# Half of a normalised row added to each expert result, and a last stage normalised in PSUM

### What is the reference?

```python
x = x + gnn(layernorm(x), adj, nodemask, ...)      # 5 rounds of aggregation and a GRU cell
x = x + ffn(layernorm(x), gate_w, gate_b, w1, b1, w2, b2, gamma, beta)

def ffn(x, ...):                                   # x is the normalised row
    topk_vals, topk_idx = top_k(x @ gate_w + gate_b, 2)
    topk_w = softmax(topk_vals)
    h = relu(einsum('bsh,ehf->bsef', x, w1) + b1)  # 16 experts, F = 256
    expert_out = einsum('bsef,efh->bseh', h, w2) + b2
    moe = sum(topk_w[..., None] * take(expert_out, topk_idx), axis=2)
    y = x + moe
    return (y - mean(y)) / sqrt(var(y) + 1e-5) * gamma + beta
```

### What was edited?

- The statistics of the second normalisation are scaled so that the row sent to the experts is half of the normalised row. The gate weights are doubled, b1 is halved, and the relu takes a scale of 2, so that gate and experts compute the same.
- In the expert stage VectorE adds that half row to each of a node's two results in the operation that applies the gate weight. The sum of the two results then holds the whole row.
- `result` holds the two results of a node side by side, and the eight rows of a partition's four nodes of a batch are contiguous. One DMA of 512 KB loads a batch, and TensorE adds two parts in place of three.
- VectorE adds beta to x1 in the expert stage, 16 adds of 128x512, one in every third pair of the 48 middle pairs.
- In the last stage ScalarE normalises from PSUM into PSUM, VectorE multiplies by gamma there, and the last add writes to the output's buffer. A PSUM bank is free once that add is done. The stage's loop is unrolled.

```diff
         x1 = sb("x1", [P, B * C, D])
-        norm2_all = sb("norm2_all", [P, B * C, 2])
         base_e = sb("base_e", [P, E])
...
-        y0, y1 = ([edges_all[:, (k * 4 + q) * N:(k * 4 + q + 1) * N].bitcast(FP32) for q in range(RING)] for k in range(K))
-        xf = [payload[q][:, :, :, :].rearrange("p c k r -> p (c k r)")[:, i * N:(i + 1) * N] for q in range(2) for i in range(2)]
-        x_beta = [adj_raw[0][:, q, :].rearrange("p (c d) -> p c d", c=C) for q in range(RING)]
+        y = [edges_all[:, q * K * N:(q + 1) * K * N].bitcast(FP32) for q in range(RING)]
         final = [adj_raw[1][:, q, :].rearrange("p (c d) -> p c d", c=C) for q in range(RING)]
...
                        8: ["map 0"], 9: ["map 1"], 10: ["map 2", "map 3"], 11: ["map"]}
+        BETA = (1, 4, 7, 10)
+        assert len(BETA) == RING and RING * (PAIRS // SLOTS - 2) == B
         LAST_NORM, LAST_COPY, LAST_WEIGHT = 1, {0: 0, 4: 1}, {3: 0, 7: 1}
...
-            first, turns = RING + 1, (B - 3 - (RING + 1)) // RING
-            for b in range(-3, first):
-                unit(b, b)
-            with eng.Fori(0, turns) as i:
-                for q in range(RING):
-                    unit(i * RING + (first + q), first + q)
-            for b in range(first + turns * RING, B + 2):
-                unit(b, b)
+            for b in range(-3, B + 3):
+                unit(b)
...
                 sp.wait_ge(res_sent[u], PAIRS // SLOTS * 2 * 16)
-            result_rows = result.rearrange("(k m p) d -> k p m d", k=K, p=P)
+            result_rows = result.rearrange("(b p r) d -> p b (r d)", p=P, r=C * K)
...
-            def move(b, static):
-                if static + 3 < B:
-                    q = (static + 3) % RING
-                    if static >= 1:
+            def move(b):
+                if b + 3 < B:
+                    q = (b + 3) % RING
+                    if b >= 1:
                         sp.wait_ge(y_ready, b)
-                    for k, dst in enumerate((y0[q], y1[q])):
-                        sp.dma_start(dst.rearrange("p (c d) -> p c d", c=C), result_rows[k][:, bass.ds((b + 3) * C, C), :]).then_inc(loaded_y[q], 16)
-                if static >= 2:
-                    q = (static - 2) % RING
-                    sp.wait_ge(final_ready, b - 1)
-                    sp.dma_start(out_rows[:, bass.ds((b - 2) * C, C), :], final[q]).then_inc(final_stored[q], 16)
+                    sp.dma_start(y[q].rearrange("p (a n) -> p a n", a=1), result_rows[:, bass.ds(b + 3, 1), :]).then_inc(loaded_y[q], 16)
+                if b >= 3:
+                    q = (b - 3) % RING
+                    sp.wait_ge(final_ready, b - 2)
+                    sp.dma_start(out_rows[:, bass.ds((b - 3) * C, C), :], final[q]).then_inc(final_stored[q], 16)
...
             pool.iota(base_e[:, :], [[REGION, E]], base=0, channel_multiplier=0, allow_small_or_imprecise_dtypes=True).then_inc(consts_set, 1)
-            pool.iota(dest[:, :, :], [[P, B * C], [T, K]], base=0, channel_multiplier=1).then_inc(consts_set, 1)
+            pool.iota(dest[:, :, :].rearrange("p (b c) k -> p b (c k)", c=C), [[P * C * K, B], [1, C * K]], base=0, channel_multiplier=C * K).then_inc(consts_set, 1)
...
                     pool.wait_ge(loaded_bias, 32)
+                    pool.tensor_scalar(bias_raw[:, 0:F], bias_raw[:, 0:F], 0.5, None, ALU.mult).then_inc(bias_split_hi, 1)
+                    pool.wait_ge(bias_split_hi, 1)
                     pool.tensor_copy(bias_hi[:, :], bias_raw[:, :]).then_inc(bias_split_hi, 1)
-                    pool.wait_ge(bias_split_hi, 1)
+                    pool.wait_ge(bias_split_hi, 2)
                     pool.tensor_tensor(bias_raw[:, :], bias_raw[:, :], bias_hi[:, :].bitcast(FP32), ALU.subtract).then_inc(bias_split, 1)
...
-            def norms(b, static):
-                if 0 <= static < B:
-                    rstd_of(b, norm3_ready, norm3[static % RING], power3_ready, rstd3_ready)
-                if 0 <= static + 1 < B:
-                    q = (static + 1) % RING
-                    pool.tensor_tensor(x_beta[q], x1[:, bass.ds((b + 1) * C, C), :], beta_sb[:, None, :].to_broadcast([P, C, D]), ALU.add).then_inc(x_beta_ready, 1)
+            def norms(b):
+                if 0 <= b < B:
+                    rstd_of(b, norm3_ready, norm3[b % RING], power3_ready, rstd3_ready)
...
-            def add_up(b, static):
-
-                if 0 <= static < B:
-                    q = static % RING
-                    pe.wait_ge(xf_ready, b + 1)
-                    if static >= RING:
-                        pe.wait_ge(yn_ready, b + 1 - RING)
-                    pe.matmul(ps_y[q][:, :], lhsT=ident[:, :], rhs=xf[q], start=True, stop=False)
-                    pe.wait_ge(loaded_y[q], (b - q) * (32 // RING) + 32)
-                    pe.matmul(ps_y[q][:, :], lhsT=ident[:, :], rhs=y0[q], start=False, stop=False)
-                    pe.matmul(ps_y[q][:, :], lhsT=ident[:, :], rhs=y1[q], start=False, stop=True).then_inc(y_ready, 1)
+            def add_up(b):
+
+                if 0 <= b < B:
+                    q = b % RING
+                    if b >= RING:
+                        pe.wait_ge(final_ready, b + 1 - RING)
+                    pe.wait_ge(loaded_y[q], (b - q) * (16 // RING) + 16)
+                    parts = y[q].rearrange("p (c k d) -> p k c d", c=C, k=K)
+                    pe.matmul(ps_y[q][:, :], lhsT=ident[:, :], rhs=parts[:, 0, :, :], start=True, stop=False)
+                    pe.matmul(ps_y[q][:, :], lhsT=ident[:, :], rhs=parts[:, 1, :, :], start=False, stop=True).then_inc(y_ready, 1)
...
                         act.wait_ge(hid_t_done, p - 1)
-                    act.activation(hid[q], ps_up[q][:, :].rearrange("p (j f) -> p j f", j=2), ACT.Relu).then_inc(hid_ready, 1)
+                    act.activation(hid[q], ps_up[q][:, :].rearrange("p (j f) -> p j f", j=2), ACT.Relu, scale=2.0).then_inc(hid_ready, 1)
                 if 0 <= static - 1 < PAIRS:
...
-            def norms(b, static):
-                if 0 <= static + 2 < B:
-                    q = (static + 2) % RING
-                    if static + 2 >= RING:
-                        act.wait_ge(y_ready, b + 3 - RING)
-                    for c in range(C):
-                        i = (b + 2) * C + c
-                        last = act.activation(xf[q][:, c * D:(c + 1) * D], x1[:, bass.ds(i, 1), :], ACT.Identity,
-                                              bias=norm2_all[:, bass.ds(i, 1), 0], scale=norm2_all[:, bass.ds(i, 1), 1])
-                    last.then_inc(xf_ready, 1)
-                if 0 <= static - 1 < B:
-                    q = (static - 1) % RING
+            def norms(b):
+                if 0 <= b - 1 < B:
+                    q = (b - 1) % RING
                     act.wait_ge(rstd3_ready, b)
-                    if static - 1 >= RING:
-                        act.wait_ge(final_stored[q], (b - 1 - q) * (16 // RING))
-                    normalised(lambda c: final[q][:, c, :], lambda c: ps_y[q][:, c * D:(c + 1) * D], norm3[q]).then_inc(yn_ready, 1)
+                    normalised(lambda c: ps_y[q][:, c * D:(c + 1) * D], lambda c: ps_y[q][:, c * D:(c + 1) * D], norm3[q]).then_inc(yn_ready, 1)
...
-            def moments(stat, norm, stat_ready, aggr_ready, ready, i):
+            def moments(stat, norm, stat_ready, aggr_ready, ready, i, halved):
...
                 v.tensor_scalar(norm[:, :, 0], norm[:, :, 0], -1.0, None, ALU.mult)
-                v.tensor_scalar(norm[:, :, 1], norm[:, :, 1], EPS, None, ALU.add).then_inc(ready, 1)
+                if halved:
+                    v.tensor_scalar(norm[:, :, 1], norm[:, :, 1], EPS, 4.0, ALU.add, ALU.mult).then_inc(ready, 1)
+                else:
+                    v.tensor_scalar(norm[:, :, 1], norm[:, :, 1], EPS, None, ALU.add).then_inc(ready, 1)
...
             def prep_moments(g, s):
-                moments(stat1, norm1[s], stat1_ready, aggr1_ready, norm1_ready, post_index(g, s))
+                moments(stat1, norm1[s], stat1_ready, aggr1_ready, norm1_ready, post_index(g, s), False)
...
             def post_moments(g, s):
-                moments(stat2, norm2[s], stat2_ready, aggr2_ready, norm2_ready, post_index(g, s))
+                moments(stat2, norm2[s], stat2_ready, aggr2_ready, norm2_ready, post_index(g, s), True)
...
                 v.tensor_copy(payload[s][:, :, :, D + 1].bitcast(I32), dest[:, bass.ds(i * C, C), :])
-                v.tensor_copy(norm2_all[:, bass.ds(i * C, C), :], norm2[s][:, :, :])
...
                     v.wait_ge(consts_set, CONSTS)
+                    v.tensor_scalar(gate_w_sb[:, :], gate_w_sb[:, :], 2.0, None, ALU.mult)
                 previous = before(g, k, first, last)
...
                         post_gate(G - 1, int(n), PARTS.index(name))
+                if SLOTS <= static < 2 * SLOTS and static % SLOTS in BETA:
+                    at = turn * (RING * C) + (BETA.index(static % SLOTS) - RING) * C
```

(20 more changed lines are left out.)

### What did one profiled run look like?

One profiled execution on the slowest core, in us unless ns is written; L12 is line 12 of the kernel. 1 busy time (PEld: TensorE's weight loads), 2 busy tenths in 40 slices (PEclk: granted clock), 3 DMA queues, 4 the chain that ended last, 5 costly groups with the idle time before them and its releaser, 6 DMA issues.

```text
span 918.1 us, 17888 instructions
## 1 busy us (share of the span) xinstructions
PE 828.7 (90%) x4642; PEld 675.5 (74%) x4643; DVE 745.5 (81%) x2437; ACT 547.3 (60%) x1096; POOL 521.7 (57%) x570
## 2 busy tenths in 40 slices
PE   6988999899999999999989999949979999995873
PEld 4666887687777778778768778739879999995331
DVE  5889989789799888978978988976865777774697
ACT  5665776585675676667567667535443455454584
POOL 3355328335535634823832742662878888887596
PEclk9999999999999999999999999979998999998897
DMA  9424101300300200210220100012334333320773
GB/s 294 116 70 149 58 1 37 104 0 26 113 0 20 89 30 12 81 47 3 70 67 0 35 12 1 30 43 69 91 102 115 101 100 101 91 72 24 219 224 105
DMA packets 77199, 67.09 MB, mean 73 GB/s; under 512 B 8833, under 2 KB 63021, under 8 KB 77132
## 3 DMA queue, kind: packets, MB, share of 16 engines
q1 hardware_dynamic: 68272, 49.39, 18.5%
q0 software_dynamic: 8704, 16.93, 5.2%
q10 hardware_dynamic: 156, 0.07, 0.0%
HBM read 44.07 MB, written 23.28 MB: 73 GB/s over the span
## 4 chain that ended last, share of the span: by engine, by line
PE 28%; issue 24%; POOL 21%; DVE 18%; ACT 3%; SPq 3%; DMA 2%; DVEq 0%; POOLq 0%; ACTq 0%
POOL dispatched L489 11%; POOL halves L473 6%; PE bank L797 4%; DVE d_sb L1184 3%; PE bank L576 3%; PE bank L759 2%; PE bank L578 2%; PE bank L577 2%; DVE t_sb L1179 2%; PE bank L747 2%; POOL norm L466 2%; SPq L362 2%; DVE norm L1290 2%; POOL result L552 2%; PE bank L749 1%
## 5 line engine op out<-in xcount | busy, mean ns | idle before, releaser
L473 POOL TENSOR_TENSOR halves<-h,halves 128x512 fp32r<-128x512 f32 x80 | 103.4, 1292 | 256.4 <-ACT halves L821 255.7
L489 POOL DMA_INDIRECT dispatched<-payload,slots x128 | 137.1, 1071 | 35.1 <-issue 35.1
L873 ACT ACTIVATE r_sb<-bank,bias_rz 128x512 f32<-128x512 f32 x80 | 54.8, 685 | 141.4 <-PE bank L578 141.4
L929 ACT ACTIVATE adj_raw<-bank 128x512 f32<-128x512 f32 x72 | 43.0, 598 | 107.7 <-PE bank L750 107.7
L576 PE MATMUL bank<-halves,w_hh_hi 128*128 128x512 f32 x240 | 95.6, 398 | 9.5 <-POOL halves L473 9.5
L821 ACT ACTIVATE halves<-bank 128x256 fp32r<-128x256 f32 (+1 forms) x188 | 93.0, 515 | 11.1 <-PE bank L769 8.8
L578 PE MATMUL bank<-halves,w_hh_hi 128*128 128x512 f32 x240 | 95.0, 396 | 0.0
L577 PE MATMUL bank<-halves,w_hh_lo 128*128 128x512 f32 x240 | 94.8, 395 | 0.0
L603 PE MATMUL bank<-edges_all,halves 128*128 128x512 f32 x320 | 89.9, 403 | 0.0
L606 PE MATMUL bank<-edges_all,halves 128*128 128x512 f32 x320 | 87.2, 394 | 0.4 <-DVE halves L1174 0.4
L889 ACT ACTIVATE n_sb<-t_sb,cols 128x256 f32<-128x256 f32 x160 | 72.6, 502 | 22.9 <-DVE t_sb L1179 20.3
(11 more groups left out here) (218 smaller groups left out, 2449.4 us busy)
## 6 DMA issues: line engine op xcount, KB each, us to landing
adj_raw<-in_adj SPq DMA_DIRECT2D x16, 1024.0 KB, 5.2
edges_all<-result SPq DMA_DIRECT2D x32, 256.0 KB, 3.1
adj_raw<-dispatched SPq DMA_DIRECT2D x120, 65.0 KB, 1.9
payload<-in_L_ffn_w SPq DMA_DIRECT2D x8, 512.0 KB, 3.6
out_x<-adj_raw SPq DMA_DIRECT2D x16, 256.0 KB, 2.2
dispatched<-payload,slots POOLq DMA_INDIRECT x128
h<-dispatched SPq DMA_DIRECT2D x24, 65.0 KB
dispatched<-pad SPq DMA_DIRECT2D x17, 65.0 KB
```

What stands on the lines that cost most here:

```text
L473: pool.tensor_tensor(h_lo[s], h[s][:, :], h_hi[s].bitcast(FP32), ALU.subtract).then_inc(h_lo_ready, 1)
L489: pool.indirect_dma_start(out=dispatched[:, :], out_offset=bass.IndirectOffsetOnAxis(ap=slots[s][:, c * K + k:c * K + k + 1], axis=0), in_ ...
```

### How long did it take before?

| | |
|---|---|
| time, median of 3 runs | 919.96 us (917.93 to 920.1) |
| span of the profiled execution | 918.1 us |
| its busy shares | TensorE 90%, VectorE 81%, ScalarE 60%, GpSimd 57% |
| DMA issues of the last stage | `result` 32 x 256 KB, output 16 x 256 KB |
| expert stage, 760 to 836 us: busy | TensorE 75.94, VectorE 56.43, ScalarE 37.41, GpSimd 62.08 us |
| last stage, 863 to 912 us: busy | TensorE 33.95, VectorE 48.38, ScalarE 36.62, GpSimd 45.00 us |

### What happened to the run time?

Run time went down by 0.83%.

The changed kernel takes 912.03 us (median of 4 runs, 910.01 to 913.29), the kernel before 919.54 us beside it (4 runs). The ratio is 0.9917, with a 95% interval of 0.989 to 0.9944: faster by 0.8%. The profiled executions span 918.1 us before and 909.1 us after.

A forecast was written before the change was run, and what follows sets the result against it. The prediction took a ring of waits in the last stage, through GpSimd's power and beta add and VectorE's held operation, as the bound: 919.96 - 8 (last stage) + 0.5 (expert stage), about 912.5 us, range 906.5 to 918.

The forecast's parts named there:

- The last stage was to give 8 us: Last stage, 16 batches after the experts: 15 turns, each shorter by 0.53 us, give 8 us.
- the expert stage was to cost 0.5 us: Expert stage: 16 beta adds on VectorE of about 0.68 us each, charged at 0.5 us in all.
- the ring, and not the sums: Last stage: no engine is bound by its sums; a ring of waits turns once per batch, 3.63 us.
- VectorE's held operation: Last stage, L1290: lasts 1.24 us, ending with GpSimd's beta add; falls to 0.15 us once that add is gone.
- VectorE's own part of a turn: Last stage: L1272 to L1290 plus some 0.25 us for the last two small operations, 2.65 us.
- Keeping the row in PSUM I price as even: Last stage: keeping the row in PSUM was priced as neither gain nor loss.
- the way from power to activations: Last stage: power's start to the end of ScalarE's four activations, 3.2 us, with some 0.3 us of hand-overs.
- A turn of 3.1 us: Last stage: two turns must hold 2.65 + 3.5 us, 3.1 us each, against 3.63 before.
- the gain put down to the add's move: Last stage: the change takes the beta add, 1.82 us, from GpSimd, so L1290 falls to 0.15 us.
- most is absorbed: Expert stage: VectorE idles 24.0 us over 32 operations waiting for ScalarE, so most of the beta adds' time is absorbed.
- The rival that the prediction named: Expert stage: each beta add delays GpSimd's scatter by its full 0.68 us, 11 us in all, ending at 923 us; slower 0.07.

### Why was the prediction right, and for which wrong reasons?

**The main cause.** The kernel got faster because the last stage's turn for a batch fell from 3.62 to 2.78 us, which took the stage from 70.24 to 57.56 us. It was long before because two things met in the ring of waits that leads from one GpSimd power through ScalarE's activations and VectorE's operations to the next. GpSimd added beta within that ring, and VectorE multiplied and added a row that lay in SBUF, which held up GpSimd's power (1.39 for 1.02 us) and its add (1.82 for 1.26 us); the late add in turn held VectorE's small in-place operation (1.24 for 0.16 us), behind which the next power starts. Two turns of the kernel before show the add, once well ahead of VectorE's last add of a batch and once beside it (timelines of GpSimd and VectorE):

```profile
861.65 1.26 POOL L568 TENSOR_TENSOR adj_raw<-x,beta_sb 128x512 f32<-128x512 f32 x1
862.14 1.32 DVE L1287 TENSOR_TENSOR adj_raw<-adj_raw 128x512 f32<-128x512 f32 x1
863.39 0.15 DVE L1290 TENSOR_SCALAR norm<-norm 128x4 f32<-128x4 f32 x1
...
865.31 1.82 POOL L568 TENSOR_TENSOR adj_raw<-x,beta_sb 128x512 f32<-128x512 f32 x1
865.35 0.66 DVE L1287 TENSOR_TENSOR adj_raw<-adj_raw 128x512 f32<-128x512 f32 x1
865.93 1.24 DVE L1290 TENSOR_SCALAR norm<-norm 128x4 f32<-128x4 f32 x1
```

Either half of the change breaks this. With the row moved to PSUM and nothing else but the loop unrolled, the old kernel took 908.04 us (ratio 0.9870), with GpSimd's add left out alone 909.80 us (0.9923); with both put back into the changed kernel the turn was 3.62 us again and the time 920.06 us (1.0004).

**The forecast of 912.5 us met 912.03 in part by luck.** The last stage was to give 8 us and gave 12.7; the expert stage was to cost 0.5 us and cost 2.9. The first error is 4.7 us and the second 2.4 the other way, so that together they leave a gain 2.3 us larger than forecast. A start of the scatter 0.8 us later, which differs by more than that from profile to profile, brings it down to the 9.0 us between the two profiled spans; the medians lie only 7.5 us apart, a difference within the spread of the runs (917.93 to 920.1 and 910.01 to 913.29 us).

**Right: the ring, and not the sums, set the pace.** The prediction took the ring of GpSimd's power, its beta add and VectorE's held operation for the limit of the last stage. The trace after has that operation at 0.16 us (forecast 0.15), and VectorE's own part of a turn at 2.65 us (forecast 2.65). Leaving out the add in the old kernel, and nothing else, shortened the turn from 3.62 to 2.92 us, where ScalarE's two sets of activations became the limit.

**Wrong: "Keeping the row in PSUM I price as even".** This step failed: it put at nothing the place of the row, which alone takes the old kernel to 908.04 us. Each of VectorE's two operations is no shorter in PSUM (0.70 for 0.68 us, 0.66 for 0.66), which is what I looked at. What changes is what they do to GpSimd: with one input in PSUM they left its power at 1.02 us and its add at 1.26; with the row put back in SBUF alone the changed kernel's power went to 1.38 us where the multiplication was already running, its turn from 2.78 to 2.98 us and its time to 914.93 us, part of which was a scatter 1.9 us longer. So the way from power to activations, forecast at 3.2 us with 0.3 us of hand-overs on top, measured 2.9 in all: the power was 0.37 us shorter, and the hand-overs on top came to 0.1. A turn of 3.1 us was forecast, 2.78 came; over 15 turns that makes 4.8 us, about the 4.7 by which the last stage gave more.

**Wrong: the gain put down to the add's move.** The prediction told the gain as the add leaving GpSimd. With the row in PSUM the add could have stayed: put back on GpSimd in the changed kernel, it left the turn at 2.78 us and the stage at 57.48 us, and the time was 908.78 us (ratio 0.9900; the interval, 0.9871 to 0.9929, overlaps that of the changed kernel, so the two times alone don't rank them).

**Wrong: "most is absorbed" in the expert stage.** For VectorE's 16 beta adds there 0.5 us was charged, and 2.9 came. VectorE does absorb them: TensorE stays busy for 75.94 of the 76 us from 760 to 836. But GpSimd, whose scatter ends that stage, issues one scatter behind another, 0.16 to 0.30 us apart, and 10 of the 16 adds held one of its operations up, by 3.3 us in sum. Without the adds the scatter took 212.73 us, with them 215.67 us, 212.80 before. The rival that the prediction named, 16 full delays of 0.68 us or 11 us, was the right mechanism at about a quarter of its size: an add that began after a scatter held it up not at all, and one that began before it by no more than was left of the add. The size isn't fixed: in the changed kernel with the row put back in SBUF the same adds lengthened 15 operations instead of 10, by 5.2 us, and the scatter took 217.58 us, against 211.98 to 212.80 in the six profiles without such adds.

The Trainium skill, in SBUF — State Buffer, section "Who interferes with whom", says that a VectorE instruction with two SBUF inputs contends with a GpSimd instruction that reads SBUF, and that one with at most one SBUF input does not, outside the modes in which VectorE uses two ports. The trace agrees on the large operations: 1.39 and 1.82 us beside operations with two, 1.02 and 1.26 us beside the same operations with one. VectorE's small in-place operation has one SBUF input and was held all the same, 1.24 for 0.16 us; no run shows in which mode it ran. The same section reports a probe in which VectorE's `tensor_tensor` did not stall a DMA that GpSimd makes, and infers a reason for it. Here it did: an indirect scatter took 1.12 to 1.40 us where 0.27 us or more of such an add was still to run as it began, 0.97 to 1.04 otherwise; the measurement decides. No run shows which part of the scatter was held.

**What the other parts are worth.** With add and row both put back, the changed kernel still has two matmuls for three, loads of 512 KB for 256 KB and no second row on ScalarE, and gains nothing (920.06 us, ratio 1.0004). Beside the main part they matter a little: with the row in PSUM the old kernel's turn was 2.90 us, set by ScalarE's two sets of activations; without the second set and the third matmul (the changed kernel with the add put back on GpSimd) it was 2.78 us. In time the two can't be told apart (ratios 0.9870 and 0.9900, with intervals that overlap): moving the row was enough, and the time shows nothing gained by the rest of the change.

### What carries over to other kernels?

Before an operation is moved off a saturated GpSimd, compare its time with that of the same operation where VectorE is idle or has an input in PSUM: here the first three adds of the stage took 1.26 us and the later ones 1.82, a sign in the old trace that it was being held. Leaving one VectorE operand in PSUM freed both engines here, with no work moved (ratio 0.9870). And a move to an engine with idle time isn't free if that engine, by its operands, holds up the one that ends the stage: here it cost 2.9 us in one profile and about 5 in another.

### What did the runs show of the hardware that was not expected?

- VectorE's place for an operand changed GpSimd's times by more than a quarter and its own by almost nothing: add 1.82 to 1.26 us, power 1.39 to 1.02 us, the multiplication itself 0.68 to 0.70 us.
- The operation that had begun clearly first went through at its own speed, and the other waited; GpSimd's add 0.04 us ahead of VectorE's was still the one that was held, 1.82 for 1.26 us. GpSimd's power took 1.38 us when VectorE's multiplication had begun 0.16 us before it, and 1.01 us when it began 0.68 us after; a scatter took 1.32 us when a beta add had begun 0.23 us before it, and 0.99 us when the add began 0.08 us after. What it lost was a little less than what was left of the other: scatters that began with 0.53, 0.45 and 0.27 us of an add still to run took 1.40, 1.32 and 1.12 us, and one with 0.16 us left took 1.01. It works the other way too: in the kernel before, VectorE's last add of a batch took 1.32 us, not 0.66, in the one turn where GpSimd's add had begun 0.49 us ahead of it.
